# A causal attention and routed linear layer on eight cores: PV steps in adjacent pairs in TensorE's order, with the maxima dealt out differently around them

## What was changed

TensorE's order alone is changed. Before, each step is: scores of pair 0, a quarter of the step's maxima, scores of pair 1, about half of them, PV of the step two back, the last quarter. After, an even step is: scores, half of the maxima, scores, the other half, PV of the step two back; an odd step is: PV of the step two back, a third of the maxima, scores, a third, scores, a third. So the PV of an even step and that of the odd step behind it stand next to each other (in the last group `fill_up` stands between them, where it has work). No instruction is added or left out.

```diff
+            def weigh_back(g, step):
+
+                if step >= LAG:
+                    weigh(g, step - LAG)
+                elif g > 0:
+                    weigh(g - 1, NS - LAG + step)
+
             def fill_up(step):
...
             for g in range(z.G):
                 for step in range(NS):
                     lo, hi = row_max.slot(g, step)
-                    a, d = lo + (hi - lo + 3) // 4, hi - (hi - lo) // 4
+                    a = lo + (hi - lo + 1) // 2
+                    if step % 2:
+                        a, d = lo + (hi - lo + 2) // 3, hi - (hi - lo) // 3
                     if g == 2 and step == 0:
                         pe.wait_ge(stacks.s_ones, 3)
+                    if step % 2:
+                        weigh_back(g, step)
+                        row_max.fill(pe, max_banks, lo, a)
                     scores(g, step, 0)
-                    row_max.fill(pe, max_banks, lo, a)
+                    row_max.fill(pe, max_banks, a if step % 2 else lo, d if step % 2 else a)
                     scores(g, step, 1)
-                    row_max.fill(pe, max_banks, a, d)
-                    if step >= LAG:
-                        weigh(g, step - LAG)
-                    elif g > 0:
-                        weigh(g - 1, NS - LAG + step)
-                    row_max.fill(pe, max_banks, d, hi)
+                    row_max.fill(pe, max_banks, d if step % 2 else a, hi)
+                    if step % 2 == 0:
+                        weigh_back(g, step)
                     if g == z.G - 1:
                         fill_up(step)
```

## The program it belongs to

```python
def attention(h, wq, wk, wv, wo):               # h: layernormed x, (2, 1024, 512), f32; 32 heads of 16
    q, k, v = h @ wq, h @ wk, h @ wv            # q and k then get rotary embeddings
    scores = einsum('bhqd,bhkd->bhqk', q, k) / sqrt(16)
    scores = where(causal, scores, finfo.min)
    out = einsum('bhqk,bhkd->bhqd', softmax(scores), v)
    return out @ wo

x = x + attention(layernorm(x))
# routed linear: 8 experts of rank 64, weighed by a softmax over the mean token
x = x + linear(layernorm(x), W_org) + delta(layernorm(x), lora_down, lora_up, coeffs)
```

## The kernel as it stood

| | |
|---|---|
| time, median of 3 runs | 396.55 us |
| lowest | 396.16 us |
| profiled execution: time, span of the slowest core | 396.9 us, 395.1 us |
| TensorE matmuls busy | 358.8 us (91%) |
| VectorE busy | 291.3 us (74%) |
| ScalarE busy | 210.5 us (53%) |
| GpSimd busy | 136.9 us (35%) |
| scores for the exponent (L1088) | 92.4 us, 384 matmuls |
| scores for the maxima (L207) | 90.4 us, 330 matmuls |
| PV (L1105) | 81.8 us, 768 matmuls |
| reductions of the maxima (L239) | 91.4 and 71.1 us, 152 and 112 instructions, 18 more of 11.4 us |

### Profiler output for the unedited kernel

The page is one execution under the profiler, slowest core; times in us unless marked ns, Lnnn a source line. Parts: engine busy times, 40 slices in busy tenths (PEclk is TensorE's granted clock), DMA queues, the critical chain, the costliest instruction groups (busy, mean ns, idle before and its releaser), DMA issues.

```text
span 395.1 us, 6276 instructions; the slowest of 8 cores (387.6 to 395.1 us)
## 1 busy us (share of the span) xinstructions
PE 358.8 (91%) x2290; PEld 189.4 (48%) x2290; DVE 291.3 (74%) x541; ACT 210.5 (53%) x338; POOL 136.9 (35%) x142
## 2 busy tenths in 40 slices
PE   0797998999899999999999999999999899699796
PEld 0686877656534433433433433433433233368675
DVE  3765997788889889789789779779779141539842
ACT  1624233331267566577567579568568668222831
POOL 1755787977240230244230239230234230200000
PEclk9998999999999999999999999999999999999969
DMA  8920238790298831342342241341011117400001
GB/s 211 324 102 2 69 92 203 176 244 21 47 238 223 225 98 34 77 108 64 75 137 65 72 136 54 84 136 56 4 55 56 50 66 144 123 0 0 2 1 53
DMA packets 22242, 38.78 MB, mean 98 GB/s; under 512 B 5316, under 2 KB 11972, under 8 KB 22212
## 3 DMA queue, kind: packets, MB, share of 16 engines
q1 hardware_dynamic: 21668, 38.26, 35.7%
q10 hardware_dynamic: 544, 0.13, 0.2%
HBM read 27.64 MB, written 10.60 MB: 97 GB/s over the span
## 4 chain that ended last, share of the span: by engine, by line
PE 67%; DVE 6%; ACT 5%; issue 3%; POOL 1%; ACTq 0%
PE bank L1105 18%; PE bank_pair L1088 15%; PE bank L207 13%; DVE row_max L239 3%; PE bank L214 3%; ACT probs L1034 3%; PE bank_pair L70 2%; PE bank_pair L72 2%; PE bank_pair L71 2%; PE bank L70 1%; PE pt L207 1%; ACT out_raw L939 1%; PE pu L70 1%; PE pu L72 1%; PE pu L71 1%
## 5 line engine op out<-in xcount | busy, mean ns | idle before, releaser
L1034 ACT ACTIVATE probs<-bank_pair 128x1024 f32<-128x1024 f32 (+1 forms) x192 | 147.4, 812 | 74.0 <-PE bank_pair L1088 73.7
L239 DVE TENSOR_REDUCE row_max<-bank 128x1 f32<-128x384 f32 (+3 forms) x152 | 91.4, 637 | 22.1 <-PE bank L214 21.1
L996 POOL TENSOR_SCALAR_AFFINE_SELECT probs<-probs 128x512 f32<-128x512 f32 x64 | 41.9, 655 | 162.9 <-ACT probs L1034 162.9
L1088 PE MATMUL bank_pair<-q_stack,k_stack 98*128 98x512 bf16 (+3 forms) x384 | 92.4, 327 | 3.5 <-ACT probs L1034 3.0
L207 PE MATMUL bank<-k_stack,q_stack 96*128 96x512 bf16 (+3 forms) x330 | 90.4, 329 | 1.3 <-DVE row_max_early_keys L239 0.6
L1105 PE MATMUL bank<-probs,v_group 128*32 128x512 f32 (+3 forms) x768 | 81.8, 498 | 2.9 <-ACT out_raw L939 2.8
L239 DVE TENSOR_REDUCE row_max_early_keys<-bank 128x1 f32<-128x512 f32 x112 | 71.1, 685 | 7.9 <-PE bank L207 7.8
L1088 PEld LDWEIGHTS bank_pair<-q_stack,k_stack 98*128 98x128 bf16 x384 | 30.2, 98 | 53.7 <-ACT probs L1034 26.4
L207 PEld LDWEIGHTS bank<-k_stack,q_stack 96*128 96x128 bf16 x330 | 29.9, 97 | 47.6 <-DVE row_max_early_keys L239 14.3
L214 PE MATMUL bank<-causal,ident_b 128*128 128x128 bf16 (+2 forms) x152 | 36.9, 243 | 0.0
L1105 PEld LDWEIGHTS bank<-probs,v_group 128*32 128x32 f32 x768 | 15.5, 108 | 29.5 <-ACT probs L1034 14.8
(11 more groups left out here) (210 smaller groups left out, 499.3 us busy)
## 6 DMA issues: line engine op xcount, KB each, us to landing
out_by_group<-out_raw SPq DMA_DIRECT2D x7, 512.0 KB, 2.6
w_in<-in_w_in SPq DMA_DIRECT2D x12, 256.0 KB, 8.3
q_stack<-q_parts SPq DMA_DIRECT2D x16, 192.0 KB, 3.5
k_stack<-k_parts SPq DMA_DIRECT2D x16, 192.0 KB, 3.6
q_stack<-in_x SPq DMA_DIRECT2D x8, 256.0 KB, 7.2
q_stack<-q_parts SPq DMA_DIRECT2D x16, 128.0 KB, 3.4
k_stack<-k_parts SPq DMA_DIRECT2D x16, 128.0 KB, 3.4
values<-in_x SPq DMA_DIRECT2D x1, 2048.0 KB, 17.9
```

Source lines behind the costliest of these rows:

```text
L239: dve.reduce_max(to, bank[:, 0:heads * width].rearrange("p (h k) -> p h k", h=heads), AX.X).then_inc(s.s_taken, 1)
L996: pool.affine_select(out=t, in_=t, compare_op=ALU.is_ge, fill=0.0, base=0, pattern=[[0, z.GH], [1, P]], channel_multiplier=-1).then_inc(s_ ...
L1034: act.activation(probs[step % RING][:, 2 * pair:2 * pair + 2, 0:w], st[pair][:, :, 0:w], ACT.Exp, scale=z.HD ** -0.5).then_inc(s_exp, 1)
L1088: mm = pe.matmul(st[pair][:, h % 2, 0:z.CT - q0(step)], ks[g % RING][0:z.ROWS + MP, kb // z.TT, h, kb % z.TT * P:(kb % z.TT + 1) * P], qs[ ...
```

## Forecast, written ahead of the run

The prediction took TensorE's order in the attention stage to set the pace. From 396.5 us it took off 9.4 for saved switches and added 2.4 for waits: 389.5 us, between 385.8 and 395.0.

## On the chip

The edit cost 2.2% of the run time.

The change made the kernel slower: the ratio of the times, after to before, is 1.0225 with a 95% interval of 1.0125 to 1.0325, so it is clearly slower, while whether by more than 2% stays open. It took 404.17, 404.48 and 407.19 us against 396.16 and 396.55 us before. In some executions the cores of a die show a lower clock and take longer, and all comparisons here leave them out, so that few times are named and some kernels have a single one. The profiled execution took 407.19 us, 396.9 before.

The account below looks back on a forecast made before the run.

Parts of the forecast that it names:

- The saved switches: TensorE, groups 0 to 6: each of 41 pairs of PVs saves one switch of about 0.23 us, 9.4 us off.
- The price of the waits: TensorE waiting for banks and at times for exponents around pairs: 0.05 to 0.06 us each pair, 2.4 us in all.
- the wait for an exponent: In odd steps, where scores stand close together, TensorE at times waits for an exponent; no size of its own.
- The banks: Three maxima banks of about 0.66 us hold VectorE through a pair's 2 us; steps with four or five maxima wait.
- strongest case for a slowdown: Bursts starve VectorE, each pair loses 0.3 us to bank waits, about 400 us; slower by over 2%: chance 0.04.
- the last group would gain little: Last group: fill-up work stands inside most pairs, and TensorE idles 3.67 us there anyway; little gain.

## Review

### Why the prediction of 389.5 us was wrong

The prediction held that TensorE's order sets the pace, that a switch to PV (the matmuls that weigh the values) and back costs about 0.23 us, that 41 pairs save it once each (9.4 us), and that waits for banks and exponents give back 0.05 to 0.06 us for a pair, 2.4 us in all. It ended at 389.5 us with a range to 395.0. The kernel came out slower by 2.25% (1.25 to 3.25%), at 404.2 to 407.2 us.

**The main cause.** TensorE waits for two engines that have slack on average but not in the new rhythm, and most of all for the exponents of ScalarE. In a group of four heads, which is 12 steps, it waits 2.84 us ahead of scores instead of 0.51. Ahead of maxima it waits 1.38 us instead of 0.64, and ahead of their transpositions 0.37 instead of 0.17. That is 3.27 us more. The pairs save 1.53 us. The group goes from 29.62 to 31.39 us, and the seven groups ahead of the last from 208.2 to 219.0, which is the loss. That the waits are the cause and not a sign of something else was shown by taking them away: with the exponents and the maxima reductions cut to a quarter of their columns in both kernels, the paired order took 0.960 of the time of the kernel before and the old order 0.977, so there pairs are faster, by 6.7 us in the whole kernel and by 4.6 us in the seven groups, which vary less.

**The saved switches: right.** The prediction put 0.23 us on a switch, from a PV of 512 columns that held TensorE for 1.00 us and one of 128 columns that held it for 0.35. Measured over all pairs the saving is 0.255 us, PV's own waits included, and 0.235 us where exponents and reductions are cut to a quarter. A pair of 512 columns holds TensorE for 1.86 us.

**The price of the waits: the step that failed.** It was set at 0.05 to 0.06 us for a pair; it measured 3.27 / 6 = 0.55 us, ten times as much. Of this about 0.09 us came with the new division of the maxima alone and 0.45 us with the pairing on top. The estimate named the wait for an exponent, but gave it no term of its own and looked at shares: ScalarE had 17.29 of 26 us busy and VectorE 21.93, so both seemed able to catch up. But a pair of scores has one pair of banks, so its next scores wait for the whole way: 0.69 us from the start of the scores to that of the exponent, 1.02 us of exponent, 0.06 us to the next scores, together 1.77 us, whatever ScalarE's share is. In the old order each step held a PV, and an odd step had 11.08 / 6 = 1.85 us of TensorE's own work between its scores and the next, just enough. The change took the PV out of that stretch, and a third of the maxima with it, and left 5.72 / 6 = 0.95 us. The difference can't be made up in the even step, where ScalarE had gone idle for up to 2.6 us instead. Step 5 of a group (the first is step 0), an odd one with full scores, shows it: 1.28 us of own work and 0.54 us of wait on average, 1.82 us in all.

How the wait depends on that work is seen in four kernels with whole exponents. With 1.85 us of own work in an odd step (the old order), 1.52 (the old order with the new division of the maxima), 1.28 (pairs, with no maxima ahead of the odd step's scores) and 0.95 (the change), TensorE waited in the odd steps of a group for 0.31, 0.28, 0.77 and 2.29 us ahead of scores.

With the exponents halved the extra cost of a group for the paired order fell from 1.77 to 0.57 us against the old order with the same cut. That measures how much of it hangs on the length of the exponent.

**The banks: named, and too small.** The prediction held that three banks keep VectorE busy for just the 2 us of a pair. In the trace VectorE ran out of filled banks 1.36 us into a pair and was idle for 0.98 us, and then TensorE waits for it in the even steps. With the reductions halved, 1.08 us of a group came off and the waits for exponents stayed, at 2.99 us. So the banks are the smaller, separate part. The prediction's strongest case for a slowdown, 0.3 us lost for each pair to banks and 400 us, had the right side but the lesser of the two waits: ahead of maxima and their transpositions only 0.94 us more are waited in a group, 0.16 us for a pair.

**The division of the maxima: no term in the sum.** The prediction took the whole change to be the pairing. With PV put back at the end of each step and only the new halves and thirds kept, the seven groups took 211.3 us: 3.1 of the 10.8 us come from that part. Pairs with the old division were not run. The third of the maxima between the pair and the scores is no cause by itself. Moved behind the scores, it left the time where it was (seven groups of 219.5 us), because the waits for exponents fell by 1.33 us in a group while those for banks rose by 1.08 and smaller ones by 0.4.

**Smaller terms.** That the last group would gain little held: it took 29.8 us on most cores, beside 28.8 to 30.6 before. Its length varies between the cores of one execution (up to 33.9 us before, 33.5 after), for a reason that stays open.

### What to carry to other kernels

Before moving work of the bottleneck engine, list for each buffer the way round (fill, wait, read, release) and compare it with the work that is left between two uses of that buffer in every step, not with the other engine's share over a window. A saving per switch shows in the time only where the work taken out of one gap is replaced there: 0.25 us were saved for each pair here, and 0.55 us of waits came for it, because 0.95 us of work stood against a way of 1.77. When one filler moves from one wait to another, as the maxima did here, expect a trade and not a gain.

### What the runs showed of the hardware

PV matmuls of 32 output partitions run on without a break across two PVs: 16 instructions of 512 columns hold TensorE for 1.86 us, twice 0.86 and 0.14 once at the end. That the way from the start of two matmuls of 512 columns to the start of the exponent that reads both takes 0.69 us, 0.26 us beyond their streaming time of 0.43, had not been reckoned with: it makes the round of a pair of banks 1.77 us long where the instruction on ScalarE takes 1.02.
